# The last two attention batches as a list of their own, and the expert program written out for 63 and 15 tiles

## The chip, the cores and the metric

The kernel runs on one core of a Trainium2 chip. The metric is device microseconds of one execution. TensorE (PE), VectorE (DVE), ScalarE (ACT), GpSimd (POOL) and SyncE (SP) each follow their own list of instructions and meet at semaphores.

## The reference

The input is 32 batches of 128 tokens with 128 features, and a context of the same shape. Everything is float32.

```
x = x + tanh(g_xattn) * attention(layernorm(x), ctx)      # 16 heads of 64, Wq Wk Wv Wo, bo
x = x + tanh(g_ffn) * experts(layernorm(x))               # 8 experts, the 2 best for each token

def experts(xt):
    logits = xt @ router_w.T
    vals, idx = top_k(logits, 2)
    g = sigmoid(vals); g = g / g.sum(-1)
    for e in range(8):
        ge = sum(where(idx == e, g, 0), -1)
        out += ge[:, None] * ((silu(xt @ w_gate[e]) * (xt @ w_up[e])) @ w_down[e])
```

## The kernel before, in words

The first part (0 to about 428 us) is attention, in a body of four batches that runs eight times (`FIRST`, a device loop, `LAST`). Each batch has a score product for two octets of heads, an exponential on ScalarE, a normalization (two multiplications of 128x512, one of four on GpSimd, the rest on VectorE), four turns of the probabilities on TensorE (`turn_probs`, four transposes each, into the banks `m`), their copies to `pT_buf` on ScalarE, the products with `v`, and the output product. Then the second layer norm (`stats_x2` on VectorE, the inverse root on GpSimd, `norm_x2` on VectorE), its transpose ("X2") and the router's logits follow, one batch behind. Scores run two batches ahead, so batches 30 and 31, the last, have no scores to fill the time of their turns.

Two batches are a unit. Behind each unit VectorE chooses the two experts of every token (`select`), GpSimd counts (`count_unit`), TensorE makes ranks ("RK"), VectorE slots from them and the gates (`gate_unit`), and GpSimd scatters the tokens' rows to `sorted_rows` in DRAM, sorted by expert, by indirect DMA (`address_unit`, `scatter_batch`). Units 0 to 13 fill one region (early), 14 and 15 another (late). The plan of a region is made on VectorE: `count_tiles` (its first step writes `pads_at`, the rows where each expert ends), `find_experts` (writes `packed`, the experts of eight tiles in a word), `find_first_rows` (writes `first_row`). SP waits for `pads_at`, writes eight pads of zero rows, waits for the plan, the scatters and the pads, and loads the tiles of 128 rows, eight of them ahead of their use (`load_tiles`).

The second part runs the expert tiles, one by one: TensorE turns a tile (L1155), makes the gate and up product (L930 to L932), turns the hidden values of the tile before (L1172) and makes the down product of the one before that (L1180), while ScalarE, VectorE and GpSimd copy, multiply and scatter the results. TensorE's list has tiles 0 to 23 and 56 to 79 written out, and a device loop of four passes of eight for 24 to 55; each eight tiles begin with a load of two `packed` words into registers (`load_values`, a TENSOR_LOAD), ahead of a tile's turn. The late tiles are loaded to `xt_late`. A group of four batches is then summed and stored; most groups are loaded while the last tiles run.

`NT` is the number of tiles of each region, room for every possible split: 64 and 16.

## Time and profile before

| | |
|---|---|
| time, median of 3 runs | 578.35 us (577.32 to 578.65) |
| profiled execution | 578.12 us, span 576.3 us |
| PE busy | 545.6 us, 95% of the span |
| PEld, DVE, ACT, POOL busy | 86%, 75%, 76%, 55% |
| clock of TensorE over the span | 0.991 of full speed |

The busy shares are averages over both parts. PE's 95% means that a gain must come out of its own list or out of its few waits; the second part's waits are those of a chain through PE, ACT and DVE and don't show as one engine's share.

### The profile page before, as it was taken

The page shows a single profiled execution, that of the slowest core. Times are in us where ns is not written, and L with a number is a line of the kernel's source. Part 1 is how long each engine was busy: PE and PEld are TensorE (multiplying, and loading weights), DVE is VectorE, ACT ScalarE, POOL GpSimd, SP SyncE. Part 2 cuts the span into 40 slices and gives each one's busy share as a digit, 9 for nine tenths or more (in the row PEclk, how much of TensorE's full clock was granted, in tenths as well). Part 3 has the DMA queues.
Part 4 walks back from the last instruction along what each step waited for, and adds up shares of the span by engine and source line. Part 5 has one row for each costly group of instructions (what it writes and reads, how often), then busy time and mean ns, then how long its engine had stood idle before and what let it go on. Part 6 is the DMA issues. An engine that isn't in the chain of part 4 may idle for free.

```text
span 576.3 us, 17948 instructions
## 1 busy us (share of the span) xinstructions
PE 545.6 (95%) x5135; PEld 497.0 (86%) x5136; DVE 431.7 (75%) x1369; ACT 435.5 (76%) x1630; POOL 316.2 (55%) x604
## 2 busy tenths in 40 slices
PE   7989999999999999999999999999889999999990
PEld 7779999999999999999999999997768877778870
DVE  3977787777888887888887888877866657656676
ACT  3778989888898988889888888988755665555550
POOL 5435553646456464645646465554556755557762
PEclk9999999999999999999999999999999999999996
DMA  8420000101010000101000020000032323354477
GB/s 237 141 67 2 20 19 12 29 12 33 5 37 9 27 27 9 37 0 37 10 27 27 9 74 6 14 9 13 20 84 72 97 73 81 101 122 116 122 274 200
DMA packets 41213, 33.31 MB, mean 58 GB/s; under 512 B 5320, under 2 KB 37200, under 8 KB 41168
## 3 DMA queue, kind: packets, MB, share of 16 engines
q1 hardware_dynamic: 30336, 17.16, 11.5%
q0 software_dynamic: 4608, 9.51, 4.9%
q10 hardware_dynamic: 6224, 6.10, 3.4%
q8 instruction: 20, 0.33, 0.3%
q14 instruction: 25, 0.20, 0.1%
HBM read 19.03 MB, written 13.73 MB: 57 GB/s over the span
## 4 chain that ended last, share of the span: by engine, by line
PE 87%; DVE 3%; ACT 3%; issue 2%; DMA 2%; POOL 2%; POOLq 0%; DVEq 0%; ACTq 0%; SPq 0%
PE sa L1023 10%; PE m L1053 10%; PE m L999 9%; PE m L1039 9%; PE pj L930 9%; PE pj L932 7%; PE pj L931 7%; PE pj L1180 6%; PE sa L930 2%; PE sb L930 2%; PE m L1155 2%; PE sb L932 2%; PE sb L931 2%; PE sa L932 2%; PE sa L931 2%
## 5 line engine op out<-in xcount | busy, mean ns | idle before, releaser
L743 ACT ACTIVATE p_buf<-sa,neg_maxa 128x128 f32<-128x128 f32 x256 | 92.6, 378 | 29.7 <-DVE neg_maxa L1433 29.7
L688 POOL DMA_INDIRECT results<-p_buf,places x80 | 77.7, 971 | 42.1 <-issue 21.8
L743 ACT ACTIVATE p_buf<-sb,neg_maxb 128x128 f32<-128x128 f32 x256 | 93.8, 381 | 0.0
L615 POOL DMA_INDIRECT sorted_rows<-rows,slot x64 | 66.2, 1034 | 33.9 <-issue 16.7
L1039 PE MATMUL m<-ident,p_buf 128*128 128x128 f32 x512 | 77.6, 275 | 2.4 <-ACT pT_buf L753 1.4
L753 ACT COPY pT_buf<-m 128x512 f32<-128x512 f32 x128 | 77.2, 604 | 2.9 <-PE m L1039 2.5
L665 POOL TENSOR_TENSOR p_buf<-p_buf,rdenb 128x512 f32<-128x512 f32 x31 | 40.5, 1306 | 70.4 <-DVE rdenb L1440 70.2
L1023 PE MATMUL sa<-qkT 64*128 64x128 f32 x512 | 66.8, 279 | 0.8 <-ACT p_buf L743 0.7
L1023 PE MATMUL sb<-qkT 64*128 64x128 f32 x512 | 66.9, 279 | 0.0
L999 PEld LDWEIGHTS m<-woT,oT 128*128 128x128 f32 x512 | 61.9, 191 | 4.3 <-ACT oT L757 1.9
L1023 PEld LDWEIGHTS sa<-qkT 64*128 64x128 f32 x512 | 59.8, 187 | 5.5 <-issue 4.6
L1328 DVE COPY qkT<-pj 128x512 f32<-128x512 f32 x64 | 44.1, 689 | 26.8 <-PE pj L932 26.7
L999 PE MATMUL m<-woT,oT 128*128 128x128 f32 x512 | 62.5, 275 | 1.4 <-ACT oT L757 1.4
L1039 PEld LDWEIGHTS m<-ident,p_buf 128*128 128x128 f32 x512 | 60.0, 146 | 3.5 <-issue 2.2
L1053 PE MATMUL m<-pT_buf,v 128*64 128x128 f32 x1024 | 63.0, 276 | 0.0
L1433 DVE TENSOR_REDUCE neg_maxa<-sa 128x4 f32<-128x512 f32 x64 | 44.0, 687 | 24.4 <-PE sa L1023 24.4
L1023 PEld LDWEIGHTS sb<-qkT 64*128 64x128 f32 x512 | 59.8, 187 | 0.0
L1053 PEld LDWEIGHTS m<-pT_buf,v 128*64 128x64 f32 x1024 | 55.2, 137 | 4.0 <-issue 0.3
L743 ACT ACTIVATION_READ_ACCUMULATOR p_buf<-sb,neg_maxb 128x1 f32 x256 | 55.8, 218 | 0.0
L743 ACT ACTIVATION_READ_ACCUMULATOR p_buf<-sa,neg_maxa 128x1 f32 x256 | 55.1, 215 | 0.0
L1180 PE MATMUL pj<-wd,p_buf 128*128 x320 | 49.2, 276 | 0.1
L757 ACT COPY oT<-m 128x512 f32<-128x512 f32 x64 | 37.8, 590 | 14.8 <-PE m L1053 14.8
(203 smaller groups left out, 1567.9 us busy)
## 6 DMA issues: line engine op xcount, KB each, us to landing
xt<-sorted_rows SPq DMA_DIRECT2D x64, 65.0 KB
qkT<-results ACTq DMA_DIRECT2D x7, 512.0 KB, 4.5
out<-qkT ACTq DMA_DIRECT2D x8, 256.0 KB, 2.6
x_in<-in_x SPq DMA_DIRECT2D x15, 128.0 KB, 2.2
c_in<-in_ctx SPq DMA_DIRECT2D x15, 128.0 KB, 2.3
results<-p_buf,places POOLq DMA_INDIRECT x80, 2.2
sorted_rows<-pad_rows SPq DMA_DIRECT2D x2, 520.0 KB
sorted_rows<-pad_rows SPq DMA_DIRECT2D x16, 65.0 KB
```

The source lines that it names most:

```text
L615: nc.gpsimd.indirect_dma_start(sorted_rows[n], bass.IndirectOffsetOnAxis(slot[:, us, b, k:k + 1], axis=0), rows[:, us * UB + b, k, :], Non ...
L688: nc.gpsimd.indirect_dma_start(results, bass.IndirectOffsetOnAxis(places[:, r:r + 1], axis=0), y[:, r, :], None)\
L743: op = nc.scalar.activation(p_buf[:, c, place, i * P:(i + 1) * P], s_ps[o][c][:, i * P:(i + 1) * P], ACT.Exp, bias=neg_max[c][:, o, i:i + ...
L753: nc.scalar.copy(pT_buf[:, o, c, :], m_ps[1 - c][:, :]).then_inc(probsT_ready[c], 1)
L930: nc.tensor.matmul(outp, ll, rh, start=True, stop=False)
L931: nc.tensor.matmul(outp, lh, rl, start=False, stop=False)
L932: return nc.tensor.matmul(outp, lh, rh, start=False, stop=True)
L999: mm = nc.tensor.matmul(m_ps[0][:, 0:P], oT[:, o, i * P:(i + 1) * P], woT[:, 4 * o + i, :], start=o == 0 and i == 0, stop=o == OB - 1 and ...
L1023: mm = nc.tensor.matmul(s_ps[o][c][:, i * P:(i + 1) * P], qq[half, 4 * o + i, tok], kk[half, 4 * o + i, tok], start=True, stop=True)
L1039: mm = nc.tensor.transpose(m_ps[1 - c][:, i * P:(i + 1) * P], p_buf[:, c, (OB * j + o) % PRING, i * P:(i + 1) * P], ident[:, :])
L1053: mm = nc.tensor.matmul(m_ps[1 - o][c * HD:(c + 1) * HD, i * P:(i + 1) * P], v[:, j // UB % BU, j % UB, o, at:at + HD], pT_buf[:, o, c, i ...
L1180: mm = nc.tensor.matmul(y_ps[r % 2][:, 0:P], hidT[:, r % 2, c * P:(c + 1) * P], wd_flat[:, bass.ds(e * (FC * P) + c * P, P)], start=c == 0 ...
```

## The change

Three things are changed. The tables shrink to `TILES` = 63 and 15 tiles (the ends of eight experts can cost seven tiles beyond the full ones, not eight). `LAST` ends two batches early, and each engine has a `closing()` list for batches 30 and 31: the turns of batch 30's second octet and all of batch 31 go to the score banks `s_ps`, batch 31's in front of the output of batch 30; both normalizations of batch 31 are wholly VectorE's; the plan of the early region stands behind them. The rank product of unit 14 moves into the expert part. And TensorE's expert program has no device loop: all 78 tiles are written out, and a `packed` word is loaded by itself, behind the gate product two tiles ahead of its first use.

```diff
+TILES = [t - 1 for t in NT]
+N_TILES = sum(TILES)
+ENDS = N_TILES - RING * (TB - 1)
...
+        self.steps = STEPS - UB if last else STEPS
...
+        def closing_bank(b, o, c):
+            return m_ps[1 - c] if (b, o) == (B - 2, 0) else s_ps[1 if (b, o) == (B - 1, 0) else 0][c]
```

GpSimd's list behind `LAST` is now:

```diff
+            root_x2(B - 3)
+            address_unit(UNITS[0] - 1, BU - 1, 16 * K * (NBODY - 2))
+            for b in range(UB):
+                scatter_batch(BU - 1, b)
+            root_x2(B - 2)
+            count_unit(UNITS[0], 0)
```

ScalarE's:

```diff
+            def closing():
+                for b in (B - 2, B - 1):
+                    for o in range(OB):
+                        for c in range(2):
+                            act.wait_ge(transposed[c], OB * b + o + 1)
+                            act.wait_ge(pv_done, OB * b)
+                            nc.scalar.copy(pT_buf[:, o, c, :], closing_bank(b, o, c)[:, :]).then_inc(probsT_ready[c], 1)
+                    if b == B - 1:
+                        move_x2(LAST.find("X2", 0, STEPS - 2))
+                    for o in range(OB):
+                        move_values(b, o)
+                gate_exps(UNITS[0], 0)
```

TensorE's, whose turns the first order piece shows, from the logits on, and its expert program:

```diff
+            def closing():
...
+                logits(b - 2, bd.find("X2", 0, j - 1))
+                for o in range(OB):
+                    values(b, j, o, [bd.values(OB * (j % UB) + o, j // UB)])
...
+                output(b)
+                for o in range(OB):
+                    if o == 1:
+                        fill("X2", 0, j - 1, bd.find("X2", 0, j), bd)
+                        pe.wait_ge(out_moved, b + 1)
+                    values(b + 1, j + 1, o, [bd.values(OB * ((j + 1) % UB) + o, (j + 1) // UB)])
+                logits(b - 1, bd.find("X2", 0, j))
+                output(b + 1)
...
+            for t in range(N_TILES):
+                if t in between:
+                    between[t]()
+                if t + 1 < N_TILES:
+                    turn(t + 1)
+                gate_up(t, expert(t))
+                ahead = word_of(t + SOON)[0] if t + SOON < N_TILES else 0
+                if ahead not in words:
+                    if ahead == NTB[0]:
+                        pe.wait_ge(plan, 2 * PLAN_STEPS)
+                    load_word(ahead)
```

VectorE's:

```diff
+            def closing():
+                b, j = B - UB, STEPS - UB
+                add_attention(b - 1)
+                stats_x2(b - 1)
+                normalize(b + 1, j + 1, 0, last_ready=probs_ready[1])
+                gate_weights(UNITS[0] - 1, BU - 1)
+                normalize(b + 1, j + 1, 1, last_ready=probs_ready[1])
+                gate_shares(UNITS[0] - 1, BU - 1)
+                norm_x2(b - 1, (b - 1) % BB, 16 * K * (NBODY - 1))
+                count_tiles(0)
+                find_experts(0)
+                add_attention(b)
+                stats_x2(b)
+                move_logits(b - 2, b % BB - 2, LAST.find("X2", 0, j - 1))
+                find_first_rows(0)
+                move_logits(b - 1, (b - 1) % BB, LAST.find("X2", 0, j))
+                select(UNITS[0], 0, [LAST.find("X2", 0, j - k) for k in (1, 0)])
+                norm_x2(b, b % BB, 16 * K * (NBODY - 1))
```

The first place is TensorE's list at the turns of batch 30. Before (`m1`, `m0` are the banks of the turns, `pj0` that of the logits):

```order
L1039 MATMUL m1<-ident,p_buf 128x128 [waits probs_readya]
L1039 MATMUL m1<-ident,p_buf 128x128 x3
L1007 MATMUL pj0<-rwT,x2T 128x8 [waits x2T_ready]
L1039 MATMUL m0<-ident,p_buf 128x128 [waits probs_readyb,out_moved]
L1039 MATMUL m0<-ident,p_buf 128x128 x3
L1039 MATMUL m1<-ident,p_buf 128x128 [waits probsT_readya,probs_readya]
L1039 MATMUL m1<-ident,p_buf 128x128 x3
L1039 MATMUL m0<-ident,p_buf 128x128 [waits probsT_readyb,last_ready]
L1039 MATMUL m0<-ident,p_buf 128x128 x3
```

And now (`sa0` and `sb0` are score banks):

```order
L1067 MATMUL m1<-ident,p_buf 128x128 [waits probs_readya]
L1067 MATMUL m1<-ident,p_buf 128x128 x3
L1067 MATMUL m0<-ident,p_buf 128x128 [waits probs_readyb,out_moved]
L1067 MATMUL m0<-ident,p_buf 128x128 x3
L1067 MATMUL sa0<-ident,p_buf 128x128 [waits probs_readya,exp_readya]
L1067 MATMUL sa0<-ident,p_buf 128x128 x3
L1067 MATMUL sb0<-ident,p_buf 128x128 [waits last_ready,exp_readyb]
L1067 MATMUL sb0<-ident,p_buf 128x128 x3
L1043 MATMUL pj0<-rwT,x2T 128x8 [waits x2T_ready]
```

The second pair of turns no longer waits for ScalarE's copy of the first (`probsT_ready`), and the logits of batch 28 stand behind all four turns instead of between the first two.

The second place is VectorE's list from the second multiplication of batch 31's first octet to `pads_at`. Before:

```order
L1446 TENSOR_TENSOR p_buf<-p_buf,rdena 128x512 [waits rden_readya]
L1446 TENSOR_TENSOR p_buf<-p_buf,rdenb 128x512 [waits rden_readyb]
L1295 TENSOR_SCALAR g_exp<-g_exp 128x4 [waits gate_exp]
L1297 RECIPROCAL g_sig<-g_exp 128x4 [waits gate_chain]
L1299 SCALAR_TENSOR_TENSOR g_sum<-g_sig 128x2 [waits gate_chain]
L1305 RECIPROCAL g_sum<-g_sum 128x2 [waits gate_chain]
L1307 SCALAR_TENSOR_TENSOR rows<-g_sig,tgates,g_sum 128x4 [waits gate_chain]
L1381 CAST pads_at<-row_ends 128x8 [waits pj_moved1]
```

And now:

```order
L1389 RECIPROCAL g_sig<-g_exp 128x4 [waits gate_chain]
L1391 SCALAR_TENSOR_TENSOR g_sum<-g_sig 128x2 [waits gate_chain]
L1532 RECIPROCAL rdena<-sumsa 128x4 [waits exp_readya]
L1532 RECIPROCAL rdenb<-sumsb 128x4 [waits exp_readyb]
L1538 TENSOR_TENSOR p_buf<-p_buf,rdena 128x512 [waits rden_readya]
L1538 TENSOR_TENSOR p_buf<-p_buf,rdenb 128x512 [waits rden_readyb]
L1397 RECIPROCAL g_sum<-g_sum 128x2 [waits gate_chain]
L1399 SCALAR_TENSOR_TENSOR rows<-g_sig,tgates,g_sum 128x4 [waits gate_chain]
L1339 TENSOR_SCALAR rows<-x1_all,mv2,rs2 128x128 [waits scattered1,rstd2]
L1339 TENSOR_SCALAR rows<-x1_all,mv2,rs2 128x128
L1473 CAST pads_at<-row_ends 128x8 [waits pj_moved1]
```

Ahead of `pads_at` now stand the two reciprocals and both multiplications of batch 31's second octet, and the two operations of `norm_x2` (L1339).

The third place is TensorE's list where a `packed` word is loaded. Before, at the end of the device loop's pass:

```order
L1180 MATMUL pj<-wd,p_buf 128x128
L1180 ISA
L1180 MATMUL pj<-wd,p_buf 128x128
L1212 REGISTER_ALU
L1212 COMPARE_AND_BRANCH
L371 TENSOR_LOAD packed [waits plan]
L1155 MATMUL m<-ident,xt 128x128 [waits xt_ready,xt_loaded1]
```

And now, in the seventh tile:

```order
L967 MATMUL sa<-wgu_lo,xtT_hi 128x512
L968 MATMUL sa<-wgu_hi,xtT_hi 128x512
L384 TENSOR_LOAD packed
L1249 MATMUL sa<-ident,p_buf 128x128 [waits hidT_ready,hid_ready]
L1249 MATMUL sa<-ident,p_buf 128x128
L1258 ISA [waits y_ready,hidT_ready]
```

The branch is gone, and the load stands behind the three gate and up products and ahead of the turn of the hidden values.

## Rows read from the trace of the kernel before

**Rows 1.** The page, section 4: the chain that ended last, share of the span by engine.

```profile
PE 87%; DVE 3%; ACT 3%; issue 2%; DMA 2%; POOL 2%; POOLq 0%; DVEq 0%; ACTq 0%; SPq 0%
```

**Rows 2.** Windows by eight expert tiles: stretch; busy us (xcount) of PE, PEld, DVE, ACT, POOL; clock, DMA share, GB/s.

```profile
493.05:506.14 13.09, 12.73 (x83) 10.54 (x82) 8.10 (x35) 7.32 (x25) 7.11 (x9) 1.00 0.44 115
506.14:519.60 13.46, 12.96 (x84) 10.65 (x82) 7.82 (x33) 7.32 (x25) 7.94 (x10) 1.00 0.52 120
519.60:532.32 12.72, 12.42 (x83) 10.50 (x82) 7.74 (x33) 7.30 (x25) 9.68 (x11) 1.00 0.42 108
532.32:544.59 12.27, 12.25 (x84) 10.47 (x82) 7.67 (x33) 7.32 (x25) 9.40 (x10) 1.00 0.44 118
544.59:556.99 12.40, 12.40 (x83) 10.50 (x82) 7.68 (x33) 7.32 (x25) 7.72 (x9) 1.00 0.94 318
```

**Rows 3.** Timeline, TensorE, behind a loop pass: start us, us, line, operation [idle before <-releaser].

```profile
510.20 0.33 PE L1155 MATMUL m<-ident,xt 128*128 128x128 f32 x1 [0.33 <-issue]
```

**Rows 4.** Timeline, TensorE, batches 30 and 31 and the first expert tile.

```profile
410.62 0.60 PE L1039 MATMUL m<-ident,p_buf 128*128 128x128 f32 x4
...
412.47 0.39 PE L1007 MATMUL pj<-rwT,x2T 128*128 128x8 f32 x2 [1.25 <-ACT x2T L731]
...
422.34 0.66 PE L1039 MATMUL m<-ident,p_buf 128*128 128x128 f32 x4 [1.02 <-POOL p_buf L665]
...
425.58 2.05 PE L999 MATMUL m<-woT,oT 128*128 128x128 f32 x16 [0.69 <-ACT oT L757]
...
427.83 0.31 PE L1155 MATMUL m<-ident,xt 128*128 128x128 f32 x1
...
429.26 0.50 PE L930 MATMUL sa<-wgu_hi,xtT_lo 128*128 x1
```

**Rows 5.** Timeline, VectorE, the same stretch.

```profile
412.42 0.68 DVE L1446 TENSOR_TENSOR p_buf<-p_buf,rdenb 128x512 f32<-128x512 f32 x1
...
413.96 0.16 DVE L1381 CAST pads_at<-row_ends 128x8 int32<-128x8 f32 x1
...
415.84 0.60 DVE L1247 TENSOR_SCALAR rows<-x_all,mv,rs 128x128 f32<-128x128 f32 x2
...
424.16 0.23 DVE L1425 SCALAR_TENSOR_TENSOR first_row<-tile_before,tile_e 128x64 int32<-128x64 f32 x1
```

**Rows 6.** SP's timeline (issues), its waits in 410:430, and DMA issues with us to landing.

```profile
415.06 5.80 SPq L457 DMA_DIRECT2D sorted_rows<-pad_rows  x8
...
425.16 3.99 SPq L474 DMA_DIRECT2D xt<-sorted_rows  x8
...
SPq L463 <- DMA sorted_rows<-rows,slot: 3.2, 1, 3.2
...
sorted_rows<-rows,slot POOLq DMA_INDIRECT x4, 4.0
...
v<-sorted_rows SPq DMA_DIRECT2D x16, 65.0 KB, 2.2
```

**Rows 7.** Timeline, ScalarE: the copies of the turned batch 30.

```profile
413.39 1.07 ACT L753 COPY pT_buf<-m 128x512 f32<-128x512 f32 x2 [0.48 <-PE m L1039]
```

**Rows 8.** Timeline, GpSimd: steps of its inverse root.

```profile
411.91 0.68 POOL L525 TENSOR_SCALAR ve<-mv 128x1 f32<-128x1 f32 x1 [1.44 <-DVE mv L1360]
...
414.99 0.19 POOL L530 TENSOR_TENSOR rs<-rs,nt 128x1 f32<-128x1 f32 x1 [0.18 <-POOL nt L529]
...
429.65 0.22 POOL L525 TENSOR_SCALAR ve<-mv 128x1 f32<-128x1 f32 x1 [3.17 <-DVE mv L1360]
```

**Rows 9.** TensorE at the end and the start of the span, and a window after the end.

```profile
561.80 1.42 PE L1180 MATMUL pj<-wd,p_buf 128*128 x8
...
566.00:568.00 2.00, 0.00 (x0) 0.00 (x0) 1.97 (x4) 0.00 (x0) 0.43 (x1) 0.50 0.89 258
...
1.56 2.93 PE L1062 MATMUL m<-ident 128*128 128x128 f32 x12 [1.56 <-POOL ident L507]
...
5.77 2.38 PE L1062 MATMUL m<-ident 128*128 128x128 f32 x18
```

More of the change, by code:

```diff
@@ L633, in body @@
             def body(bd):
-                for j in range(STEPS):
+                for j in range(bd.steps):
                     us, q = divmod(j, UB)
@@ L648, in body @@
                         address_unit(bd.unit(us - 2), us, None if bd.second else 16 * K * (bd.it - 1))
-                    if bd.last and j == 2:
-                        for b in range(UB):
-                            scatter_batch(us, b)
-                    elif not bd.first and not (bd.last and j == 3):
+                    if not bd.first:
                         scatter_batch(us, q)
@@ L655, in body @@
                         residual(bd.unit(us + 2), us, 16 * bd.it + 32)
-                    if not (bd.last and j + 1 >= STEPS):
-                        normalize_last(bd.batch(j) + 1, j + 1)
+                    normalize_last(bd.batch(j) + 1, j + 1)
             def normalize_last(b, j):
@@ L792, in body @@
             def body(bd):
-                for j in range(STEPS):
+                for j in range(bd.steps):
                     n = bd.batch(j)
@@ L879, in tiles_body @@
                         between[r]()
-                    if not (last and r == RING - 1):
+                    if not (last and r == ENDS - 1):
                         high(t + 1, r + 1)
@@ L1103, in body @@
             def body(bd):
-                for j in range(STEPS):
+                for j in range(bd.steps):
                     n = bd.batch(j)
@@ L1441, in normalize @@
                 for c in range(2):
-                    if (o, c) == BY_POOL and not early:
+                    if (o, c) == BY_POOL and last_ready is None:
                         continue
@@ L1487, in body @@
             def body(bd):
-                for j in range(STEPS):
+                for j in range(bd.steps):
                     n = bd.batch(j)
@@ L1524, in body @@
                         stats_x(bd.unit(us + 3), (us + 1) % BU, 16 * ((us + 3) // 2 + 1) + 16 * bd.it)
-                    if q == 0 and not bd.first and not (bd.last and j == 2):
+                    if q == 0 and not bd.first:
                         gate_unit(bd.unit(us - 2), us)
@@ L1605, in _, with last_ranks @@
             stats_x2(B - 1)
-            tiles_body(0, first=True, between={0: lambda: gate_weights(UNITS[0], 0),
+            def last_ranks():
+                gate_weights(UNITS[0], 0)
+                for name, part, ref, f in LAST.slot(STEPS - 1, "H"):
+                    if name == "RK":
+                        move(name, part, f, ref % BU)
+            tiles_body(0, first=True, between={0: last_ranks,
                                                1: lambda: move_logits(B - 2, BB - 2, LAST.find("X2", 0, STEPS - 1)),
```

203 lines of the change are left out of this document (107 added, 96 removed).

## Prediction

> **What bounds the kernel now.** The chain that ended last comes first: 87% of it is TensorE [rows 1], so a gain has to shorten TensorE's own list or a wait in it. The windows cut at the starts of every eighth expert tile then show where that list loses time [rows 2]: a block of eight tiles takes 12.27 and 12.40 us where its code is written out (tiles 62 to 77), but 13.09, 13.46 and 12.72 us in and just behind the device loop (tiles 38 to 61), with TensorE's clock at 1.00 in all of them. In each loop pass one transpose is preceded by a third of a microsecond of "issue" [rows 3]: nothing releases TensorE there, it works through the loop's branch and the load of the `packed` word. The timeline of TensorE from 410 us on shows the last two batches (30 and 31) [rows 4]: their turns begin at 410.62 and the second output product ends at 427.63; in between it waits 1.25 us for `x2T`, 1.02 for GpSimd's share of batch 31 and 0.69 for `oT`; with a second 0.69 and a 0.33 of the same form these are 4.0. The first expert tile is turned at 427.83 and its gate product starts at 429.26.
>
> The third thing to read is what that first turn needs besides TensorE. SP may load tile 0 when the pads are written, the rows scattered and `first_row` is there. VectorE writes `pads_at` at 413.96 and `first_row` at 424.16 [rows 5]; SP issues the pads from 415.06 over 5.80 us, is released by the scatter's landing after 3.2 us, and issues the first tile at 425.16; the late tiles' loads of the same form took 2.2 to land [rows 6]. The first tile's data were thus barely ahead of TensorE, in near 427.2: with an idle TensorE the first turn would have come half a microsecond earlier, no more.
>
> **1. The two tiles less.** 63 and 15 tiles instead of 64 and 16. A tile of written-out code costs 12.27/8 = 1.53 and 12.40/8 = 1.55 us [rows 2], in which one load of `packed` per eight is contained; as many loads stay as there were, so I take 1.5 for a bare tile. **-3.0 us** (2.9 to 3.1). What follows the last tile (scatter, last group, store) is the same list and moves along.
>
> **2. The loop written out.** The blocks of tiles 38 to 61 exceed the mean of the two written-out ones (12.34) by 0.75, 1.12 and 0.38 us, in sum 2.25 [rows 2]. The new code has no branch, and loads a word behind a gate product two tiles ahead instead of ahead of a transpose (third order piece); that load still occupies TensorE's queue, as it did in the written-out blocks that are my measure, so I count it unchanged. Tiles 24 to 37 are in the loop too, but VectorE's plan for the late region delays them, and I give them 0.3. Against that, 0.3 of the 1.12 may be a late tile and not the loop. Lower bound: only the issue waits of 0.33 in four passes, 1.3 [rows 3]; upper: the whole 2.25 and as much again for the unread pass as the others have on average, 0.75, 3.0. I take **-2.3 us**.
>
> **3. The closing list.** TensorE's own work is the same: 8 sets of four transposes, 4 sets of values, 2 outputs. What changes is where the turns go: the second pair of batch 30 and all of batch 31 go to score banks, free by then, so no turn waits for a copy out of `m`, and batch 31's are done behind batch 30's values. The wait of 1.25 for `x2T` moves behind the four turns and is covered by them (0.60 us a set by itself [rows 4]); GpSimd's part goes to VectorE, so the 1.02 is gone, and one `oT` wait of 0.69 is covered by turns. New ones: values of batch 30 wait for the third of ScalarE's copies, which begin behind its `x2T` copy near 412.3 and take 1.07 for two [rows 7], so they start near 413.9, 1.1 us behind the turns; the second output waits for `oT` as before, with the `x2T` copy ahead of it, 0.9. Waits 1.1 + 0.9 = 2.0 instead of 4.0, or about 4.7 by the starts of the matmuls, whose modelled ends cover part of each gap: TensorE ends its list near 424.8, 2.8 us early.
>
> That is not the gain. On VectorE (second order piece) two full normalizations of batch 31 and the two products of `norm_x2` now stand ahead of `pads_at`. A normalization is two multiplications of 0.68, 0.61 apart, and two reciprocals of about 0.1: +1.4; `norm_x2` +0.5 [rows 5]. So `pads_at` comes 1.9 later at least, at 415.9. `norm_x2` must also wait for GpSimd's root of batch 29, done at 415.18 before [rows 8]. GpSimd's first step of it took 0.68 us under such a multiplication of VectorE and 0.22 at 429.65 without one [rows 8]; two more multiplications now run under its later steps, so it may end up to 0.9 later. I take `pads_at` at 416.2, +2.2 (bounds 1.9 and 2.8).
>
> The Trainium skill's "SBUF — State Buffer" (the engine's shared port pair) says that a VectorE operation with two SBUF inputs and a GpSimd operation that reads SBUF exclude each other for the whole instruction, and the longer row agrees. By that rule each of two small GpSimd steps would wait out a multiplication, and `pads_at` would be at its late bound.
>
> SP then issues the first pad at 417.3. Eight issues took 5.80 us, and 3.99 for the eight tile loads [rows 6]: the last is out between 421.3 and 423.1. Its landing is not shown; the nearest rows are 2.2 us for the late tiles and 4.0 for the scatters, which share the time with the pads [rows 6]. So the pads are in between 423.2 and 426.8, middle about 424.7 (the scatters start as before or up to 0.9 later, behind the same root). `first_row` is no longer the gate: it came 10.2 us behind `pads_at` [rows 5], and some 3 of these were the normalization, `norm_x2`, the choice of unit 14 and waits, which now stand elsewhere: near 423.3. SP's word load and first issue took 0.8 behind `first_row`, 1.0 with the waits in front: issue at 425.7, landing about 2 us later, **first turn near 427.7** instead of 427.83, TensorE standing idle for some 3 us. Tile 0's gate product then follows in 1.2 instead of 1.43, since VectorE's slot and attention work no longer lies between. **-0.3 us**; bounds: pads in at 423.2 makes the first turn 426.2 (-1.8), pads at 426.8 makes it 429.8 (+1.8).
>
> **4. Moved to tiles 0 and 1.** The rank product of unit 14 (0.37 us on TensorE) and VectorE's two slot steps move from ahead of tile 0 behind its gate product: the same instructions, 0. VectorE's choice of unit 14 now precedes tile 0, in the idle time: 0. SP's loads of tiles 56 to 62, unrolled, stay seven tiles ahead: 0 (if a load were late, at most 0.5).
>
> **The sum.** -3.0 - 2.3 - 0.3 = -5.6 us on an execution of 578.12 us (span 576.3 and 1.8 around it): 572.5. That execution lies 0.23 below the median of the three runs, 578.35, so the forecast is **572.7 us**, 1.0% faster.
>
> **The rivals.**
> *A, the pads are quick.* If their landing is at its early bound and the stall nearly vanishes, most of the 2.8 us of the closing list arrive: -3.0 - 2.3 - 2.3 = -7.6, 570.7. For it: TensorE's saving is real. Against: the 5.80 us of issue and two units more of VectorE work ahead.
>
> *B, the idle time costs the clock.* At the end of the span TensorE's last product ends at 563.2 and the granted clock is 0.50 in 566 to 568 [rows 9]; the stall forecast here is of that length, about 3 us with one transpose at its end. If the clock falls, the first tiles run at half speed: at the start of the span 12 products took 2.93 us (0.24 each) and soon after 18 took 2.38 (0.13) [rows 9], so the low phase lasted up to some 4.5 us and cost half of it. -5.6 + 2.2 = -3.4, 574.9. Against: the clock was 1.00 behind the waits of 1.25, and the fall may come later than the stall lasts.
> The Trainium skill's "TensorE: Matmul & The Clock Gate" (The HAM clock gate) says that the throttled state is the default and that activity releases it, which speaks against opening a stall here. By it B would come about whenever the stall is long enough.
>
> *C, only the tiles are gained.* The excess of the loop blocks is not the loop but the register steps ahead of each product and late tiles, which stay: -3.0 - 0.3 = -3.3, 575.0. For it: the issue waits of 0.33 explain 1.3 of the excess at most. Against: they stand once per pass [rows 3], and the written-out blocks take the same register steps.
>
> *D, slower: the low clock stays.* If the clock falls in the stall and the expert tiles, of which each waits for two other engines, do not win it back, each tile at half clock costs about 1.45 us more, since TensorE is busy nearly the whole of a block at full speed (12.25 of 12.27 [rows 2]). It decides from the fourth tile (5.6/1.45 = 3.9); eight such tiles: -5.6 + 11.6 = +6.0, 584.3. Against: at the start of the span the products were fast again from 5.77 on [rows 9], with a gap on the way.
>
> **How the numbers follow.** Forecast 0.51 (571.3 to 574.2), A 0.13, B 0.14, C 0.11, D 0.07, no change 0.04. The range takes A and B and C: from 570.2 to 576.0 leaves out D, no change, and the edge of A. This measurement can tell about 0.2% from no change: faster 0.89, within 0.2% 0.04, slower 0.07.
>
> **What would show it.** Eight transposes in `sa` and `sb` and an output ending near 424.8; `pads_at` near 416.2; SP's first tile load near 425.7 behind the pads, with TensorE idle for about 3 us in front of the first turn near 427.7; blocks of tiles 38 to 61 near 12.4 us, save the one around tile 48; 78 gate products; clock 1.00 throughout. Wrong: a first turn before 426.5 (A), a granted clock of 0.50 behind 424 (B, D), loop blocks still at 13 us (C).

## The result and the profile after

The changed kernel takes **576.06 us** (median of 7 runs, 574.42 to 577.06) against 578.65 (7 runs of the kernel before in the same rounds, 577.32 to 580.48): ratio 0.9953, 95% interval 0.9933 to 0.9972. The profiled execution took 576.35 us, its span is 574.3 (before 576.3), the clock over the span 0.985 (before 0.991). I had forecast 572.7 and -5.6 us; this comparison gives -2.6. Measured twice more, on two chips (below), the same kernel gave 0.9928 and 0.994: three comparisons, on average 0.994, or -3.5 us.

TensorE's timeline around the end of attention (start us, us, line, operation, [idle before <-releaser]):

```profile
410.59 1.04 PE L1067 MATMUL m<-ident,p_buf 128*128 128x128 f32 x8
...
413.94 1.97 PE L1093 MATMUL m<-pT_buf,v 128*64 128x128 f32 x32 [1.12 <-ACT pT_buf L864]
415.84 0.65 PE L1067 MATMUL sa<-ident,p_buf 128*128 128x128 f32 x4
...
422.58 2.05 PE L1035 MATMUL m<-woT,oT 128*128 128x128 f32 x16 [0.37 <-ACT oT L778]
428.87 0.47 PE L1230 MATMUL m<-ident,xt 128*128 128x128 f32 x1 [4.23 <-DMA xt<-sorted_rows]
...
430.33 0.79 PE L966 MATMUL sa<-wgu_hi,xtT_lo 128*128 x1
```

It answers to [rows 4]. The list of attention ends at 424.63, where 424.8 was forecast, and the wait of 1.12 for ScalarE's copies is there. But the first expert tile is turned at 428.87, not at 427.7 (before: 427.83), and behind it the first gate product piece takes 0.79 instead of 0.50 us.

VectorE's timeline, against [rows 5]:

```profile
415.83 0.60 DVE L1339 TENSOR_SCALAR rows<-x_all,mv,rs 128x128 f32<-128x128 f32 x2 [0.51 <-POOL rs L548]
416.34 0.17 DVE L1473 CAST pads_at<-row_ends 128x8 int32<-128x8 f32 x1
...
422.84 0.22 DVE L1517 SCALAR_TENSOR_TENSOR first_row<-tile_before,tile_e 128x64 int32<-128x64 f32 x1
```

GpSimd's, steps of the root and the first and last of the four scatters, against [rows 8]:

```profile
412.75 0.76 POOL L544 TENSOR_TENSOR rs<-ve,minus_half 128x1 f32<-128x1 f32 x1 [0.18 <-POOL ve L543]
413.68 0.74 POOL L545 TENSOR_TENSOR nt<-ve,rs 128x1 f32<-128x1 f32 x1 [0.18 <-POOL rs L544]
...
416.86 1.25 POOL L633 DMA_INDIRECT sorted_rows<-rows,slot  x1 [0.85 <-DVE rows L1339]
...
421.19 1.47 POOL L633 DMA_INDIRECT sorted_rows<-rows,slot  x1 [0.30 <-issue]
```

The same two scatters in the kernel before:

```profile
416.24 1.18 POOL L615 DMA_INDIRECT sorted_rows<-rows,slot  x1 [0.85 <-POOL rows L605]
...
420.26 0.95 POOL L615 DMA_INDIRECT sorted_rows<-rows,slot  x1 [0.30 <-issue]
```

And SP's issues with its wait, against [rows 6]:

```profile
417.43 4.43 SPq L475 DMA_DIRECT2D sorted_rows<-pad_rows  x8
426.93 3.99 SPq L492 DMA_DIRECT2D xt<-sorted_rows  x8
...
SPq L481 <- DMA sorted_rows<-rows,slot: 4.1, 1, 4.1
```

`pads_at` (416.34) and `first_row` (422.84) come where they were forecast. Last to arrive are the scattered rows: the pads' issues end at 421.86, SP waits 4.1 more, to 425.96, and issues the first tile 0.97 later. The last scatter is issued at 421.19 and takes until 422.66; before, the four were through at 421.21.

The clock behind the idle time, by windows (columns as in [rows 2]):

```profile
424.00:427.00 3.00, 0.63 (x6) 0.44 (x4) 1.42 (x8) 1.69 (x3) 1.35 (x8) 1.00 0.00 0
427.00:434.00 7.00, 4.36 (x14) 3.56 (x15) 2.29 (x11) 1.39 (x5) 1.77 (x7) 0.52 0.35 76
434.00:437.00 3.00, 3.00 (x20) 2.39 (x19) 1.70 (x9) 1.73 (x6) 0.00 (x0) 0.99 0.02 5
```

TensorE's clock fell to its lower level (0.50, 1.2 GHz) at 427.23, in the middle of an idle time of 4.2 us, and stayed there for 6.8 us. From the first gate product to tile 4's, 7.59 us pass; before it was 6.34. So there are two losses at the start: 1.07 us by a later first gate product, 1.25 in the four tiles behind it.

Behind tile 4, the blocks cut as in [rows 2]:

```profile
495.94:508.51 12.57, 12.41 (x84) 10.52 (x82) 7.96 (x35) 7.31 (x25) 6.99 (x9) 1.00 0.43 114
508.51:521.18 12.67, 12.67 (x83) 10.56 (x81) 7.68 (x33) 7.31 (x25) 8.03 (x10) 1.00 0.58 133
521.18:533.51 12.33, 12.33 (x84) 10.51 (x81) 7.73 (x33) 7.38 (x25) 9.40 (x10) 1.00 0.49 122
533.51:545.63 12.12, 12.12 (x83) 10.46 (x81) 7.57 (x33) 7.29 (x25) 9.26 (x10) 1.00 0.36 98
```

The loop's excess in tiles 38 to 61 is down from 2.25 to 0.5 us, so these blocks gained 1.7. Tiles 4 to 76 as a whole gained 1.74 and not the 2.3 of the forecast: tiles 6 to 29, written out in both kernels, took 0.88 us longer (41.08 instead of 40.20), which eats what the other tiles gained. The difference of the two profiles, by the starts of gate products: +1.07 (first), +1.25 (to tile 4), -1.74 (tile 4 to 76), -2.96 (from there to the last, two tiles fewer) = -2.38 us. The spans differ by 2.0 only: behind the last gate product the changed kernel takes 17.2 us and the kernel before 16.8.

### The profile page after: what moved, and what is told of

Read it like the earlier page. It is cut to its first block, busy times and chain, and to the rows that moved or that the text cites. A ratio compares the mean times of both kernels' runs of the same rounds, so it can differ in the third digit from the quotient of the medians.

```text
span 574.3 us, 17785 instructions
## 1 busy us (share of the span) xinstructions
PE 543.2 (95%) x5115; PEld 496.5 (86%) x5115; DVE 429.0 (75%) x1362; ACT 432.7 (75%) x1624; POOL 313.7 (55%) x601
## 4 chain that ended last, share of the span: by engine, by line
PE 88%; DVE 3%; ACT 3%; DMA 2%; issue 2%; POOL 1%; SPq 0%; POOLq 0%; ACTq 0%; DVEq 0%
PE sa L1059 10%; PE m L1093 10%; PE m L1067 9%; PE pj L966 9%; PE m L1035 9%; PE pj L968 7%; PE pj L967 7%; PE pj L1258 5%; PE sb L966 2%; PE sa L966 2%; PE m L1230 2%; PE sb L967 2%; PE sb L968 2%; PE sa L968 2%; PE sa L967 2%
## 5 line engine op out<-in xcount | busy, mean ns | idle before, releaser
L708 POOL DMA_INDIRECT results<-p_buf,places x78 | 75.9, 973 | 39.3 <-issue 21.8
L1067 PE MATMUL m<-ident,p_buf 128*128 128x128 f32 x488 | 73.9, 275 | 1.0 <-ACT pT_buf L774 1.0
L774 ACT COPY pT_buf<-m 128x512 f32<-128x512 f32 x120 | 72.4, 603 | 0.8 <-PE m L1067 0.3
L1067 PEld LDWEIGHTS m<-ident,p_buf 128*128 128x128 f32 x488 | 57.2, 146 | 1.6 <-issue 1.4
L1258 PE MATMUL pj<-wd,p_buf 128*128 x312 | 47.8, 276 | 0.0
```

The source lines that it names most:

```text
L708: nc.gpsimd.indirect_dma_start(results, bass.IndirectOffsetOnAxis(places[:, r:r + 1], axis=0), y[:, r, :], None)\
L774: nc.scalar.copy(pT_buf[:, o, c, :], m_ps[1 - c][:, :]).then_inc(probsT_ready[c], 1)
L1067: mm = nc.tensor.transpose(bank[:, i * P:(i + 1) * P], p_buf[:, c, (OB * j + o) % PRING, i * P:(i + 1) * P], ident[:, :])
L1258: mm = nc.tensor.matmul(y_ps[r % 2][:, 0:P], hidT[:, r % 2, c * P:(c + 1) * P], wd_flat[:, bass.ds(e * (FC * P) + c * P, P)], start=c == 0 ...
```

## The experiments

All ratios are to the kernel before, in the same rounds; "4 to 76" is the time from tile 4's gate product to tile 76's (before 118.39 us, changed 116.65).

**1. One half alone.** The experts alone: the attention lists of before, and from the changed kernel only

```diff
+TILES = [t - 1 for t in NT]
...
-            with pe.Fori(3, NTB[0] - 1) as it:
-                tiles_body(it)
+            for t in range(N_TILES):
...
```

> The attention end of the kernel before with the changed expert program (63 and 15 tiles, written out). Theory S (what is missing lies at the start of the expert part: the first turn comes 1.07 us later instead of 0.3 earlier, and a clock of 0.50 costs tiles 0 to 3 another 1.3): this kernel has neither, so it should gain all that the changed kernel gained behind tile 4, 2.3 + 2.4 = 4.7 us against the kernel before, ratio 0.992, with the clock at 1.00 throughout and the first gate product near 429.3. Rival W (the written-out program itself loses what it gains, by extra steps of TensorE's sequencer about every 8.3 tiles): the blocks of tiles 8 to 30 are as slow here as in the changed kernel, and the gain stays at 4.7 and doesn't reach the 5.3 that I forecast for tiles and loop together; were W wrong, it would be 5.3 or more.

Measured: 574.14 us, ratio **0.9916** (0.9899 to 0.9933). First gate product 429.46, clock 1.00. The closing list alone, that is, the changed kernel with

```diff
-TILES = [t - 1 for t in NT]
+TILES = NT
...
+            with pe.Fori(3, NTB[0] - 1) as it:
+                tiles_body(it)
```

> The closing list alone, with 64 and 16 tiles and the device loop of the kernel before. Theory S: the late scatters put the first turn 1.1 us later and the idle time brings the clock down to 0.50, so it is 2.2 to 2.4 us slower than the kernel before, ratio 1.004. Rival (my forecast's term, that the closing list is worth -0.3): ratio 0.9995. The trace should show TensorE's list of attention ending near 424.6, about 4.2 us without work, and the first four or so tiles at 1.6 to 2.5 us.

Measured: 580.39 us, ratio **1.0033** (1.0021 to 1.0046); first turn 428.25 behind 3.70 us of idle time, tile 4 at 437.39 (before 435.60), blocks of tiles 38 to 61 at 13.12, 13.13 and 12.73 (before 13.09, 13.46 and 12.72). Theory S stands on both sides: the closing list, worth -0.3 in my sum, costs about 2 (1.2 to 2.7 by the interval), and the expert program gains 4 to 6. Rival W can't be judged by the time, whose interval takes in 4.7 and 5.3, but the trace bears it out: with the attention lists of before, tiles 4 to 76 took 116.22 us, near the changed kernel's 116.65.

**2. The clock alone.** TensorE is kept at work in the stall:

```diff
+BUSY = 32
...
             load_word(0)
+            for i in range(BUSY):
+                nc.tensor.transpose(s_ps[0][0][:, (i % 4) * P:(i % 4 + 1) * P], ident[:, :], ident[:, :])
             turn(0)
```

> The changed kernel with 32 transposes of ident into a free score bank ahead of the first turn, some 3.7 us of TensorE work in a stall of 4.2; nothing else is touched. Theory S says the granted clock stays at 1.00 and tiles 0 to 4 take 6.3 us again instead of 7.6: 1.2 to 1.4 us faster than the changed kernel, ratio to the kernel before 0.993. Rival: the first tiles wait for their loads and the copies of the other engines anyway, the low clock cost nothing, and the time is that of the changed kernel, 0.9953. A second rival: the transposes keep the clock up but the first turn queues behind them and loses it again.

Measured: 574.45 us, ratio **0.9933** (0.9918 to 0.9948). TensorE's timeline:

```profile
424.31 3.66 PE L1291 MATMUL sa<-ident 128*128 128x128 f32 x32
428.33 0.33 PE L1231 MATMUL m<-ident,xt 128*128 128x128 f32 x1 [0.36 <-DMA xt<-sorted_rows]
```

The clock stays at 1.00, and from the first gate product to tile 4's it is 6.66 us instead of 7.59. That much, 0.9 (and 0.7 in experiment 6), is the clock's. The other 0.3 against the kernel before (6.34) are most likely the work moved into tiles 1 and 2, the rank product among it: with the attention lists of before (experiment 1) it is 6.35. The profile gained more: 4 to 76 took 114.69 instead of 116.65, with the same code there. That was not expected by any theory. The whole time does not show the clock's share: 0.9933 is within the changed kernel's three ratios, 0.9928 to 0.9953, so this price rests on the traces.

**3. Is it where the code stands?** TensorE's sequencer steps (waits and register operations, whose starts the trace has) show it. Starts in ns behind the gate product of the tile before, in the changed kernel:

```
tile 18   wait 908, wait 1034, register 1140, register 1242, register 1368, product at 1488
tile 44   wait 920, wait 1046, register 1306, register 1408, register 1504, product at 1606
```

One step takes 0.26 instead of 0.11 us. This chain of steps is as long as a tile (1.48 us), so the product is late. Such a step comes once in 240 to 270 recorded instructions of TensorE, and each has a 16 KB transfer on the queue that the profile calls "instruction" 0.6 to 2 us behind it. It is there in all profiles with written-out tiles, but not at the same place. Theory K is that the place of the code decides. It is tried with fewer transposes than in experiment 2:

```diff
-BUSY = 32
+BUSY = 8
```

> The changed kernel with only 8 transposes of ident ahead of the first turn (0.9 us of work, 16 instructions of TensorE), so that about 3.3 us of idle time stay. Theory K (the extra steps of TensorE's sequencer, 0.15, 0.07 and 0.09 us about every 8.3 tiles, come with the blocks of 256 instructions, and whether they cost depends on where in a tile they fall; with 64 instructions more they fell on the down product's register step and tiles 5 to 76 took 114.7 instead of 116.6 us): the clock falls as in the changed kernel, but the steps move by some 16 instructions, to the down product's step, and tiles 5 to 76 take 115 us: 1.5 us faster than the changed kernel, ratio 0.9927. Rival: the extra steps go with the fallen clock or with the late start and not with the place of the code; then they stand at the gate product's step as before, tiles 5 to 76 take 116.6 and the ratio is 0.995.

Measured: 572.45 us, ratio **0.992** (0.9906 to 0.9934); 4 to 76 took 115.14, and the steps stood partly here and partly there. The time is the one that theory K forecast, and yet K can't be right: the early plan (below) has TensorE's code unchanged and took 114.66. So the changed kernel itself was run again, twice, with no edit:

> The changed kernel once more, not a line different, for a second profile. In eight profiles so far an extra step of TensorE's sequencer (0.15 us, then 0.07 and 0.09 in the tiles behind) stood ahead of each 16 KB transfer of instructions, once in 240 to 270 instructions. Where it fell on the steps ahead of a gate product, tiles 4 to 76 took 116.2 to 116.7 us (changed kernel, experts only, early scatter); on the down product's step 114.7 to 115.1. The kernel with the early plan has TensorE's list of the changed kernel in the same order, and yet the better place. Theory V (the place differs from one load of a program to the next): this second profile may show the steps on the down product and tiles 4 to 76 in 114.7, 574.4 us in all, and its times are spread over 2.5 us as the first ones were (574.42 to 577.06). Rival K (the place is fixed by the code): the steps stand in tiles 11, 19, 27, 35, 44, 52, 61 and 69 ahead of the gate product again, and tiles 4 to 76 take 116.6.

> The changed kernel a third time. Theory V (where the extra steps fall differs from load to load of one program) allows either picture: 20 or so tiles of 1.54 to 1.66 us and tiles 4 to 76 in 116.2 to 116.7, or 9 of them and 114.7 to 115.1; it forbids that the slow start changes: first turn 427.9 to 428.9, clock at 0.50 behind it for 3.4 or 6.8 us. A rival is that the two pictures belong to the chip.

Measured: 574.18 us, ratio **0.9928** (0.9912 to 0.9944), and 574.89, ratio **0.994** (0.992 to 0.996). The windows from tile 4's to tile 76's gate product, of the changed kernel, of its second profile and of the kernel before:

```profile
437.92:554.58 116.66, 114.02 (x737) 96.32 (x736) 74.30 (x323) 68.56 (x221) 77.17 (x83) 1.00 0.42 113
```

```profile
436.60:551.47 114.87, 112.67 (x737) 96.01 (x736) 74.48 (x323) 68.55 (x221) 77.21 (x83) 1.00 0.41 115
```

```profile
435.60:553.99 118.39, 115.18 (x735) 96.72 (x736) 74.93 (x323) 68.65 (x221) 77.21 (x83) 1.00 0.43 115
```

One program, two times 1.8 us apart, at one clock. Tile 44 in both, TensorE's timeline (the tile's turn of the next one, and its gate product): first the changed kernel's first profile, then its second.

```profile
505.38 0.27 PE L1230 MATMUL m<-ident,xt 128*128 128x128 f32 x1
505.53 0.49 PE L966 MATMUL sa<-wgu_hi,xtT_lo 128*128 x1
```

```profile
503.16 0.27 PE L1230 MATMUL m<-ident,xt 128*128 128x128 f32 x1
503.19 0.48 PE L966 MATMUL sa<-wgu_hi,xtT_lo 128*128 x1
```

0.15 us from turn to product in the one, 0.03 in the other; in the second profile the long step stands ahead of the down product, at 502.38, and the sequencer's next wait is shorter by as much. The third profile has the first picture (4 to 76 in 116.43). So the place isn't fixed by the code. Nor by the chip: the second profile here and the kernel with the root first, which has the same list for TensorE and the other picture (116.53), were taken on one. Whether it is the load of the program, as theory V has it, or something else stays open.

**4. Two tiles.** All 80 written out:

```diff
-TILES = [t - 1 for t in NT]
+TILES = NT
```

> The changed kernel with 64 and 16 tiles, all 80 written out. My forecast's first term: two tiles are worth 3.0 us, so this one is 3.0 us slower than the changed kernel, ratio 1.0005 to the kernel before. Rival: a tile of the late region costs more than 1.5 (its loads and the first results' loads share the queues) or less, because the tail hangs on the loads of the results and not on TensorE; then the difference is not between 2.7 and 3.3.

Measured: 576.23 us, ratio 0.9976 (0.9966 to 0.9986), 0.36% or 2.1 us above the mean of the changed kernel's three. The profiles give the term more sharply: from first to last gate product 127.72 us, the second profile of the changed kernel, with clock and step place alike, 124.76: 2.96. The whole time shows less, since by its profile this kernel had an earlier first gate product (428.75, where the changed kernel has 429.24 to 430.33) and 16.8 us behind the last one instead of 17.1 to 17.3. Why two tiles fewer go with a longer end stays open.

**5. The start: what arrives last.** Scatters and `pads_at` early:

```diff
+            address_unit(UNITS[0] - 1, BU - 1, 16 * K * (NBODY - 2))
+            scatter_batch(BU - 1, 0)
             root_x2(B - 3)
-            address_unit(UNITS[0] - 1, BU - 1, 16 * K * (NBODY - 2))
-            for b in range(UB):
-                scatter_batch(BU - 1, b)
+            scatter_batch(BU - 1, 1)
...
                 stats_x2(b - 1)
+                find_ends(0)
+                gate_unit(UNITS[0] - 1, BU - 1)
                 normalize(b + 1, j + 1, 0, last_ready=probs_ready[1])
-                gate_weights(UNITS[0] - 1, BU - 1)
                 normalize(b + 1, j + 1, 1, last_ready=probs_ready[1])
-                gate_shares(UNITS[0] - 1, BU - 1)
+                count_ends(0)
+                count_starts(0)
+                find_experts(0)
                 norm_x2(b - 1, (b - 1) % BB, 16 * K * (NBODY - 1))
-                count_tiles(0)
-                find_experts(0)
```

> The changed kernel with pads_at and the gates of unit 13 ahead of batch 31's normalizations on VectorE, and GpSimd's first pair of scatters ahead of its inverse root of batch 29, the second pair behind it. Theory S (the first tile load waits for the last scatter's landing, 425.97 in the changed kernel, behind pads_at at 416.3 and a root slowed by VectorE's multiplications): pads_at at 411.6, last scatter landed near 423.5, first tile issue at 424.4 instead of 426.93, first turn near 426.4, idle time 1.7 us, clock at 1.00: 2.4 + 1.3 = 3.7 us faster than the changed kernel, ratio 0.989. Rival F (first_row is next in line at 422.8 to 423.5): issue at 424.3, the same number, so the two are told apart by what released SP. Rival N: VectorE's work ahead of batch 31's normalizations delays TensorE's turns of batch 31 and eats 1 us of it, ratio 0.991.

Measured: 574.71 us, ratio **0.9932** (0.9913 to 0.9952). SP's issues and its wait, and GpSimd's last scatter:

```profile
412.64 4.89 SPq L475 DMA_DIRECT2D sorted_rows<-pad_rows  x8
425.58 3.99 SPq L492 DMA_DIRECT2D xt<-sorted_rows  x8
...
SPq L481 <- DMA sorted_rows<-rows,slot: 7.1, 1, 7.1
...
422.00 1.23 POOL L633 DMA_INDIRECT sorted_rows<-rows,slot  x1 [0.30 <-DVE mv L1452]
```

The pads are 4.8 us earlier and it helps nothing by itself: the first tile waits 7.1 us for the scatters, the last of which I had put behind the root, at 422.00. Only 1.35 us are won at the first tile load. So it is the scatters, and with them the root. Even of this, little is left: the first gate product comes at 428.83, 1.50 us earlier than in the changed kernel, but tile 4's at 437.42, only 0.51 earlier. The clock was low from 428.08 to 434.90, a later stretch that lies almost wholly on the tiles, and tiles 0 to 4 took 8.58 us, where two kernels at a clock of 1.00 took 6.66 (experiment 2) and 6.89 (experiment 7).

**6. The early plan.** VectorE's list reordered, nothing else:

```diff
+                    if bd.last and j == bd.steps - 1:
+                        gate_weights(UNITS[0] - 1, BU - 1)
                     run("H")
...
                 stats_x2(b - 1)
+                find_ends(0)
+                gate_shares(UNITS[0] - 1, BU - 1)
+                count_ends(0)
                 normalize(b + 1, j + 1, 0, last_ready=probs_ready[1])
-                gate_weights(UNITS[0] - 1, BU - 1)
                 normalize(b + 1, j + 1, 1, last_ready=probs_ready[1])
-                gate_shares(UNITS[0] - 1, BU - 1)
                 norm_x2(b - 1, (b - 1) % BB, 16 * K * (NBODY - 1))
-                count_tiles(0)
+                count_starts(0)
                 find_experts(0)
+                count_before(0)
                 add_attention(b)
+                place_rows(0)
...
-                find_first_rows(0)
```

> The changed kernel with another order of VectorE's closing list alone: the gates of unit 13 begin in VectorE's idle time ahead of the rank product's copy, pads_at, the gate shares and the first count of the plan stand ahead of batch 31's normalizations (so that GpSimd's root of batch 29 isn't under two multiplications), and first_row is finished around batch 30's attention, ahead of its statistics. Theory S (the start of the experts hangs on the last scatter's landing, and the idle time behind TensorE's list costs the clock): root done near 414.3 instead of 415.8, scatters issued by 420 and landed near 422.3, first_row near 421.5, first tile issue near 423.3 instead of 426.93, first turn near 425.2, TensorE idle for 0.5 us, clock at 1.00: 3.7 us earlier and 1.3 us of clock, 5 us faster than the changed kernel, 571.1, ratio to before 0.987. Rival F (the scatters' landing is held by their own number, not by their start, as in the kernel with the early scatters): landing at 424, first turn 427, ratio 0.993.

Measured: 571.24 us, ratio **0.9901** (0.9887 to 0.9915), between theory S (0.987) and rival F (0.993).

```profile
426.36 0.33 PE L1230 MATMUL m<-ident,xt 128*128 128x128 f32 x1 [1.32 <-DMA xt<-sorted_rows]
```

The first turn stands behind 1.32 us of idle time, 2.5 us earlier than in the changed kernel, and behind this idle time, too, the clock fell, for 3.4 us. The scatters had landed at 423.6, where S had 422.3: the root still took 3.6 us. With 10 transposes in that time:

```diff
+BUSY = 10
...
             load_word(0)
+            for i in range(BUSY):
```

> The early plan with 10 transposes of ident ahead of the first turn, 1.15 us of work in its idle time of 1.3. Theory B (idle time costs the clock even when it is short: 1.6 us between the starts of two instructions and 1.1 more behind the first turn brought 3.4 us at 0.50): the clock stays at 1.00, tiles 0 to 4 take 6.4 us instead of 7.36: 1.0 us faster than the early plan, 570.2, ratio 0.988. Rival: the gap of 1.1 us behind the first turn is enough to bring the clock down, then nothing changes, 0.990.

Measured: 571.57 us, ratio **0.9888** (0.9873 to 0.9903): clock 1.00, 6.67 us to tile 4 instead of 7.36, but the first turn was 0.5 us later in this profile. The two intervals overlap.

**7. The root by itself.** `norm_x2` of batch 29 ahead of both normalizations:

```diff
+                find_ends(0)
+                gate_unit(UNITS[0] - 1, BU - 1)
+                count_ends(0)
+                norm_x2(b - 1, (b - 1) % BB, 16 * K * (NBODY - 1))
                 normalize(b + 1, j + 1, 0, last_ready=probs_ready[1])
-                gate_weights(UNITS[0] - 1, BU - 1)
                 normalize(b + 1, j + 1, 1, last_ready=probs_ready[1])
-                gate_shares(UNITS[0] - 1, BU - 1)
-                norm_x2(b - 1, (b - 1) % BB, 16 * K * (NBODY - 1))
-                count_tiles(0)
+                count_starts(0)
                 find_experts(0)
                 add_attention(b)
+                find_first_rows(0)
...
-                find_first_rows(0)
```

> The changed kernel with VectorE's list so ordered that GpSimd's root of batch 29 runs while VectorE has only small operations or none: pads_at, the gates of unit 13, the first count of the plan, then norm_x2 of batch 29 (VectorE waits there for the root), and only then the two normalizations of batch 31; first_row ahead of batch 30's statistics. Theory S with the port rule: the root takes 2.2 to 2.6 us instead of 3.9 (changed kernel) or 3.6 (early plan), the first scatter starts near 415.5 instead of 416.86 or 417.36, the last has landed near 422.5, the first tile is issued at 423.4, the first turn is at 425.8 directly behind TensorE's list, which is 0.8 us later than in the early plan. No idle time, clock at 1.00: first gate product at 427.1 and tile 4's at 433.4, 1.6 us earlier than in the early plan, 569.6 us, ratio 0.987. Rival: first_row becomes the last to arrive, or TensorE's list ends as much later as the loads come earlier: then it is the early plan's time, ratio 0.990.

Measured: 571.88 us, ratio **0.9892** (0.9875 to 0.9909). GpSimd's steps, then TensorE:

```profile
412.56 0.57 POOL L544 TENSOR_TENSOR rs<-ve,minus_half 128x1 f32<-128x1 f32 x1 [0.18 <-POOL ve L543]
413.31 0.32 POOL L545 TENSOR_TENSOR nt<-ve,rs 128x1 f32<-128x1 f32 x1 [0.18 <-POOL rs L544]
413.81 0.19 POOL L546 TENSOR_TENSOR nt<-nt,rs 128x1 f32<-128x1 f32 x1 [0.18 <-POOL nt L545]
...
425.78 0.33 PE L1230 MATMUL m<-ident,xt 128*128 128x128 f32 x1
427.88 0.30 PE L1230 MATMUL m<-ident,xt 128*128 128x128 f32 x1 [1.76 <-DVE xtT_lo L1660]
```

The same steps take 0.57, 0.32 and 0.19 us with VectorE idle or at small operations, where they took 0.76, 0.74 and 0.42 under its multiplications; the root is done in 2.6 us instead of 3.9. By the Trainium skill's "SBUF — State Buffer" (the shared port pair), who is second waits out the other's instruction; the trace agrees, with 0.74 us for a step under a multiplication and 0.32 for the same step without. By this rule of the Trainium skill, the prediction had said, `pads_at` of the changed kernel would be at its late bound, 416.8; it came at 416.34. Of its two steps under the second pair of multiplications, the one at 413.68 took 0.74 us, and the one at 414.61, which began in the middle of a multiplication, 0.42. The first turn is directly behind TensorE's list. But this list ends at 425.9 instead of 424.6, as the normalizations of batch 31 now come later: that is the second half of the rival, and the time is the rival's. What is next I had not seen: TensorE then waits 1.76 us for the low half of tile 0, which VectorE makes behind `norm_x2` of batch 30. With that order turned round:

```diff
-                norm_x2(b, b % BB, 16 * K * (NBODY - 1))
...
             closing()
-            add_attention(B - 1)
...
             low(0, 0)
+            norm_x2(B - 2, (B - 2) % BB, 16 * K * (NBODY - 1))
+            add_attention(B - 1)
             stats_x2(B - 1)
```

> The kernel with the root first, and in VectorE's list the low half of tile 0 ahead of batch 30's second normalization and batch 31's attention (there the first gate product waited 1.76 us for that low half, behind a root of GpSimd). The first turn stands directly behind TensorE's list, at 425.8, its low half is done by 426.8, the first gate product starts at 427.1 instead of 428.10: 1.0 us faster than with the root first, 570.9, ratio 0.9875. Rival: tile 1 then waits for what tile 0 no longer waits for (batch 30's rows and X2 stand ahead of its turn), and nothing is gained. By theory V each profile may also show the extra steps at either place, 1.7 us apart; the median of the times is what counts.

Measured: 573.26 us, ratio **0.9917** (0.9896 to 0.9939). Missed: ScalarE, then TensorE.

```profile
425.39 1.28 ACT L879 ACT_TABLE_LOAD   x1
...
426.79 0.25 ACT L888 CAST xtT_hi<-m 128x128 fp32r<-128x128 f32 x1
```

```profile
427.51 0.30 PE L1230 MATMUL m<-ident,xt 128*128 128x128 f32 x1 [1.35 <-DVE xtT_lo L1658]
```

The low half needs ScalarE's high half, and that stands behind a table load of 1.28 us which waits for batch 28's and 29's experts. The gate product came 0.4 us earlier, the clock fell for 3.4 us behind this gap, and the comparison can't tell it from the one before. ScalarE's timeline of the kernel with the root first had shown it:

```profile
425.69 1.28 ACT L879 ACT_TABLE_LOAD   x1
...
427.09 0.25 ACT L888 CAST xtT_hi<-m 128x128 fp32r<-128x128 f32 x1
```

There the high half was done at 427.34 and VectorE began the low one at 427.46, so VectorE's order had cost about 0.1 us.

The early plan, with or without transposes, and the root first are the fastest: 0.989 to 0.990, where the changed kernel gave 0.9928 to 0.9953. The interval of the early plan (up to 0.9915) just meets the lowest of the changed kernel's (from 0.9912).

## Why the prediction was wrong

By its own steps:

**1, two tiles, -3.0: right for the tiles.** 2.96 between first and last gate product. That what follows the last tile "moves along" held less well: it took 17.2, 17.1 and 17.3 us instead of 16.8.

**2, the loop written out, -2.3 (1.3 to 3.0): the mechanism was right, the size hangs on a step that I did not know.** The loop blocks lost their excess (2.25 to 0.5), and the closing list with the loop left in (experiment 1) keeps 2.0 of it. From tile 4 to 76 it is -1.7 in the profile of the first comparison, -2.0 in the third and -3.5 in the second, by where the long sequencer steps fall. Rival C's mechanism (the excess of the loop blocks stays) is out, though not by the time.

**3, the closing list and the pads, -0.3: this failed, in two places.** TensorE's end (424.8; 424.63), `pads_at` (416.2; 416.34), `first_row` (near 423.3; 423.06 with its length) and the cover of the waits were right, save that the second output waited 0.37 for `oT` and not 0.9. First, I let the pads' landing set the load (424.7) and put the scatters aside as "as before or up to 0.9 later". They started 0.62 later as I had bounded it, but their issues also took longer, 5.8 instead of 5.0 us, and they arrived last, at 425.96: first turn 428.87 instead of 427.7, inside its bound of 429.8. The rows had the price: the pads' last issue at 420.86 and SP's wait of 3.2 [rows 6] put the scatters' landing in the kernel before at 424.06, only 0.3 before `first_row`, and up to 0.9 later is 425.0, behind the 424.7 that I took for the pads. In the two repeats SP's first tile load went out at 426.06 and 426.31 instead of 426.93, the first turn at 427.92 and 428.29: on average 0.7 later than forecast. The gate product followed the turn in 1.47, 1.32 and 1.47 us, where 1.2 was forecast. Second, "clock 1.00 throughout": the clock fell in all three profiles, which was **rival B**, with a chance of 0.14 and a price of +2.2; against the 6.66 us of experiment 2, tiles 0 to 4 took 0.7, 0.9 and 1.1 more in the three profiles (7.36, 7.59, 7.74), probably because the first tiles are partly waits for other engines. The three times (576.06, 574.18, 574.89) lie around those of rivals B (574.9) and C (575.0) and can't tell them apart; the trace can, and it shows B's clock on top of a later start. Against B I had held that waits of 1.25 had not cost the clock and that the fall might come later than the stall lasts; it came at 427.23, 2.6 us into the stall. The forecast's own stall was 3 us; the row at the end of the span [rows 9] had shown the fall after as much. By the Trainium skill's "TensorE: Matmul & The Clock Gate" (The HAM clock gate) the low state is what an idle engine goes back to; the trace agrees, with 0.50 from 427.23 on, while TensorE stood idle.

**4, moved to tiles 0 and 1, 0: it was about 0.3.** At a clock of 1.00, tiles 0 to 4 take 6.66 us with the moved work (experiment 2) and 6.35 without (experiment 1); tile 2 alone has 2.08 instead of 1.89.

The sum again with what was measured: -3.0 (tiles), -1.7 to -3.5 (loop), 0.0 to +1.1 (first gate product, forecast -0.3), +1.0 to +1.4 (tiles 0 to 4: clock and moved work): -2.4 to -5.5 for single profiles, of which 0.3 to 0.5 was lost again behind the last gate product. That the two repeats came nearer to the forecast's 572.7 (574.18, 574.89) is partly luck: in the second profile the long steps stood where they cost nothing. Rival A (quick pads, a first turn before 426.5) is out, and rival D (clock stays low) too: it was back after 3.4 or 6.8 us.

## What to carry to other kernels

Shortening an engine's list in front of a transfer is worth nothing until the chain that starts the transfer is shorter too; list everything that the load waits for, and price each as if it were the last, the indirect scatters behind a small engine's scalar steps above all. A new idle time on TensorE has a price of its own in the clock, here 0.7 to 1.1 us in the changed kernel and 1.7 to 1.9 in experiment 5, where the low stretch lay almost wholly on the tiles; transposes without use kept the clock up in the traces, but no comparison of whole times shows their gain. And a gain of half a percent in long written-out code should be measured in more than one comparison.

## What the hardware showed

Instruction transfers, by the queues of a window from 476 to 526 us: the kernel before, in its device loop, and then the changed kernel.

```profile
q14 instruction: 3, 0.02, 0.2%
```

```profile
q8 instruction: 4, 0.07, 0.6%
q14 instruction: 4, 0.03, 0.3%
```

The loop fetches nothing on q8; written-out code fetches 16 KB each 12 to 16 us. In the trace, one step of the sequencer ahead of each such transfer is 0.15 us longer, with two more of some 0.07 and 0.09 in the three tiles behind. Between two of them lie 240 to 270 recorded instructions (weight loads, products, waits and register operations). The Trainium skill's "Advanced Engine Details and Errata" (ISA Cache) gives cache lines of 16 KB, 256 instructions, and the count agrees. Over the expert part that is 1.8 us or nothing, depending on where in a tile's list the step falls: in six of the twelve profiles with written-out tiles it stood ahead of gate products (116.2 to 116.7 us), in five ahead of down products (114.7 to 115.5), in one in both (115.1). That the transfers cause the long steps is argued from their order in time; no run took them away.

The clock fell where TensorE stood idle between two starts for 4.5, 4.0, 3.9, 3.5, 3.2, 2.8, 2.1 and 1.6 us with a second gap of 1.1 to 1.3 behind it, and once for 1.7 us alone, and it stayed low for 3.4 or 6.8 us. It did not fall behind one gap of 1.1 or 1.2, and in the kernel with the root first not behind one of 2.1.
